# Mask pieces, squares and final loads issued in another order

## What was changed

Mask pieces 10 and 11 get a place in the third ring slot, which stands empty until the fourth narrow block, with semaphores of their own. They are issued right after piece 9, ahead of the third narrow block's weights, and ScalarE sums them one and two units earlier than before, each in a unit of its own. The pieces from 32 on are issued and summed in groups of 8, 16 and 8 behind jobs 5, 6 and 7, where it was 8 behind each of jobs 5 to 8. The 64 squares follow units 42, 44 and so on to 64 and then units 65 to 116, where it was units 58 to 121; the bias that they need is made ahead of pieces 12 to 15. In the final stage, the load of the second product's rows for tiles 8 to 10 (it waits for stores of the last jobs) moves behind the outputs of tiles 5 to 7; later ones stand behind the load of x1.

```diff
--- before.py
+++ after.py
@@ -253,7 +253,10 @@
 FIRST_UNIT = units_of("a", JA[0])
 
 
-SQUARES = {58 + n: n for n in range(4 * NT)}
+AHEAD = {5: (32, 8), 6: (40, 16), 7: (56, 8)}
+
+
+SQUARES = {42 + 2 * n if n < 12 else 53 + n: n for n in range(4 * NT)}
 
 
 def host_layouts(W, mask, baseW, gateW, loraA, loraB):
@@ -382,8 +385,9 @@
     def mpiece(q):
         if q < 8:
             return xT[:, 8 * D + q * 2048:8 * D + (q + 1) * 2048]
-        if q == 10:
-            return misc[:, 8320:10368]
+        if q in (10, 11):
+            z = 2 * SLOT + (q - 10) * 2048
+            return ring[:, z:z + 2048]
         return reg[:, (q % 2) * 2048:(q % 2 + 1) * 2048]
 
     wsum = reg[:, 0:1024].bitcast(F32)
@@ -425,7 +429,7 @@
 
     s_w = [sem(f"s_w{i}") for i in range(5)]; s_wa = sem("s_wa")
     s_n = [sem(f"s_n{i}") for i in range(NARROW)]
-    s_m = pair("s_m"); s_m10 = sem("s_m10"); s_lb = pair("s_lb")
+    s_m = pair("s_m"); s_mw = pair("s_mw"); s_lb = pair("s_lb")
     s_x = [sem(f"s_x{i}") for i in range(NT)]
     s_me = [sem(f"s_me{i}") for i in range(8)]
     s_st = [sem(f"s_st{i}") for i in range(4)]; s_id = sem("s_id")
@@ -465,12 +469,12 @@
     NPIECE = 64
 
     def piece_sem(q):
-        return s_me[q] if q < 8 else s_m10 if q == 10 else s_m[q % 2]
+        return s_me[q] if q < 8 else s_mw[q - 10] if q in (10, 11) else s_m[q % 2]
 
     def piece_count(q):
-        if q == 10:
+        if q in (10, 11):
             return 16
-        return 16 * (q // 2 - (4 if q % 2 == 0 and q > 10 else 3))
+        return 16 * (q // 2 - (4 if q > 11 else 3))
 
     def wait_mask(eng, q):
 
@@ -487,7 +491,7 @@
                 for q in range(q0, q0 + n):
                     if q in (8, 9):
                         g.wait_ge(c_wm, 1)
-                    if q >= 11:
+                    if q >= 12:
                         wait_mask(g, q - 2)
                     g.dma_start(mpiece(q), mk[q // 8][:, (q % 8) * 2048:
                                                       (q % 8 + 1) * 2048]
@@ -503,6 +507,8 @@
 
             def columns(c):
 
+                if c == 3:
+                    wait_mask(g, 11)
                 g.dma_start(wslot(c), wtn[c - 1]).then_inc(s_n[c], 16)
 
             def weights(item, dst, src):
@@ -551,9 +557,8 @@
                 token_rows(t)
             mask_of(8, 1)
             token_rows(NT - 1)
-            mask_of(9, 1)
+            mask_of(9, 3)
             columns(2)
-            mask_of(10, 2)
             mask_of(12, 4)
             columns(3)
             mask_of(16, 8)
@@ -561,12 +566,9 @@
             a_piece(JA[4], 1)
             mask_of(24, 8)
             a_piece(JA[5], 0)
-            made = 32
             for j in range(5, len(JA)):
                 a_piece(JA[j], 1)
-                if made < NPIECE:
-                    mask_of(made, 8)
-                    made += 8
+                mask_of(*AHEAD.get(j, (0, 0)))
                 if j + 1 < len(JA):
                     a_piece(JA[j + 1], 0)
             weights(AG_ITEM[0], wslot(AG_ITEM[0], KC * AGW), ag)
@@ -642,8 +644,12 @@
                     sy.wait_ge(c_mm, CNT.mm_of["b", PACE[t][0] * SW, PACE[t][1]])
                 if t == 0:
                     wait_store(sy, CNT.store_of["b", G0[-1]])
+                sy.dma_start(fx(t), x1s[t]).then_inc(s_fx[t % 3], 16)
+                if t < 8:
+                    load_z(t)
+
+            def load_z(t):
                 c = 0 if t < 8 else 2 * SW
-                sy.dma_start(fx(t), x1s[t]).then_inc(s_fx[t % 3], 16)
                 wait_store(sy, CNT.store_of["b", t])
                 sy.dma_start(fz(t)[:, c:], stg["b"][t][:, c:]
                              ).then_inc(s_z[t % 3], 16)
@@ -659,6 +665,8 @@
                                  fo(n)).then_inc(s_out[OUT[n][0]], 16)
                 if t + 3 < NT:
                     load_final(t + 3)
+                for r in ((8, 9, 10) if t == 7 else (t + 3,) if 7 < t < NT - 3 else ()):
+                    load_z(r)
             for n in range(2 * NT - 4, 2 * NT):
                 b, uses = OUT[n]
                 sy.wait_ge(s_out[b], 16 * (uses + 1))
@@ -846,7 +854,7 @@
             mask_sums(4)
             mask_sums(5)
             after = {1: [6, 7], CNT.mm_of["a", 0, 15]: [8], CNT.mm_of["a", NW, 12]: [9],
-                     CNT.mm_of["a", NW, 15]: [10, 11]}
+                     CNT.mm_of["a", NW, 13]: [10], CNT.mm_of["a", NW, 14]: [11]}
             for kind, job, tiles in steps():
                 if kind == "tg":
                     tg += 1
@@ -1251,24 +1259,22 @@
             masked(JA[1], 0)
             for t in range(2, NT):
                 centred(t)
+            v.wait_ge(c_xs, NT)
+            v.tensor_scalar(S("nm0", 0, NT), S("xs", 0, NT), -1.0 / D, None,
+                            ALU.mult).then_inc(c_nm, 1)
             mask_set(8, 4)
             masked(JA[2], 0)
             mask_of(12, 4)
             masked(JA[3], 0)
-            v.wait_ge(c_xs, NT)
-            v.tensor_scalar(S("nm0", 0, NT), S("xs", 0, NT), -1.0 / D, None,
-                            ALU.mult).then_inc(c_nm, 1)
             mask_of(16, 8)
             masked(JA[4], 0)
             masked(JA[4], 1)
             mask_of(24, 8)
             masked(JA[5], 0)
-            made = 32
             for j in range(5, 10):
                 masked(JA[j], 1)
-                if made < NPIECE:
-                    mask_of(made, 8)
-                    made += 8
+                if j in AHEAD:
+                    mask_of(*AHEAD[j])
                 masked(JA[j + 1], 0)
             between(0)
             between(1)
```

## What the kernel has to compute

```python
# x: (1, 16384, 4096) f32; weight, mask, base_W: 4096 x 4096
block_mask = mask.reshape(nb, 32, kb, 32).sum(axis=(1, 3)) > 0      # 32 x 32 blocks
w_masked = weight * repeat(block_mask)
x = x + layernorm(layernorm(x) @ w_masked.T)
h = layernorm(x)
logits = h @ gate_W.T                       # 28 experts, top 2, softmax
lora = lora_B(lora_A(h) * gates * 2.0)      # rank 8
x = x + layernorm(h @ base_W.T + lora)
```

## Baseline

| what | value |
| --- | --- |
| median of 3 runs | 2063.41 us |
| profiled execution, its time | 2059.52 us |
| its span, slowest core (all cores) | 2058.0 us (2043.0 to 2058.0) |
| TensorE matmul busy | 1919.0 us (93%) |
| VectorE busy, ScalarE busy | 761.0 us (37%), 534.1 us (26%) |
| granted TensorE clock, mean of the cores | 0.983 to 0.987 |
| TensorE waits for masked ring weights | 35.6 us in 3 waits, the longest 14.3 us |
| TensorE waits for base weights' DMA | 8.5 us in 2 waits, the longest 6.6 us |
| median time to landing, square and residual loads | 10.2 us |

### Its profile

The page is one execution under the profiler, slowest core; times in us unless marked ns, Lnnn a source line. Parts: engine busy times, 40 slices in busy tenths (PEclk is TensorE's granted clock), DMA queues, the critical chain, the costliest instruction groups (busy, mean ns, idle before and its releaser), DMA issues.

```text
span 2058.0 us, 27985 instructions; the slowest of 8 cores (2043.0 to 2058.0 us)
## 1 busy us (share of the span) xinstructions
PE 1919.0 (93%) x10406; PEld 1011.4 (49%) x10562; DVE 761.0 (37%) x1537; ACT 534.1 (26%) x1401; POOL 90.5 (4%) x170
## 2 busy tenths in 40 slices
PE   0697999999999899799999999999999999999896
PEld 0586885444444344344564444444456444444342
DVE  6575443332233248676077771000005132100155
ACT  0223222434243231222311232221121112211244
POOL 3100000000010000000000000000000000000000
PEclk9998999999999999899999999999999999999998
DMA  9998999997899978987759994355514988648895
GB/s 153 170 168 146 161 158 204 215 201 179 153 201 199 185 211 225 254 214 168 178 132 204 262 265 104 83 108 102 103 44 122 238 235 232 169 84 166 220 301 205
DMA packets 95606, 366.46 MB, mean 178 GB/s; under 512 B 10736, under 2 KB 45552, under 8 KB 77168
## 3 DMA queue, kind: packets, MB, share of 16 engines
q0 software_dynamic: 23904, 167.47, 48.5%
q1 hardware_dynamic: 32400, 165.72, 24.8%
q10 hardware_dynamic: 39168, 31.47, 4.9%
HBM read 450.30 MB, written 81.79 MB: 259 GB/s over the span
## 4 chain that ended last, share of the span: by engine, by line
PE 80%; DMA 12%; DVE 3%; issue 2%; ACT 1%; another core or an unknown queue 1%; DVEq 0%; SPq 0%; POOL 0%; ACTq 0%; POOLq 0%
PE ps L777 73%; DMA misc<-x 6%; PE ps L754 3%; PE ps L789 3%; DMA ring<-bw 2%; DMA x1s<-xT 2%; DMA misc<-wt 1%; PE ps L741 1%; DMA stga<-evs 1%; DVE xT L1117 1%; DMA xT<-stga 1%; DVE misc L1021 0%; DVE bst L1121 0%; DVE misc L1113 0%
## 5 line engine op out<-in xcount | busy, mean ns | idle before, releaser
L777 PE MATMUL ps<-ring,xT 128*128 128x512 bf16 (+1 forms) x7924 | 1599.4, 359 | 52.8 <-DVE ring L979 35.6
L777 PEld LDWEIGHTS ps<-ring,xT 128*128 128x128 bf16 x8064 | 789.3, 98 | 834.6 <-issue 55.0
L896 ACT ACTIVATE evs<-ps 128x512 bf16<-128x512 f32 (+1 forms) x272 | 147.6, 543 | 1037.1 <-PE ps L789 602.8
L777 PE MATMUL ps<-misc,xT 128*128 128x257 bf16 (+1 forms) x1015 | 173.8, 329 | 22.5 <-DMA xT<-xp 11.5
L954 DVE TENSOR_REDUCE msum<-reg 128x2 f32<-128x2048 bf16 x52 | 118.8, 2286 | 161.9 <-DMA reg<-mk 161.9
L898 ACT ACTIVATE ps<-ps 128x512 f32<-128x512 f32 (+1 forms) x288 | 155.8, 541 | 0.0
L777 PEld LDWEIGHTS ps<-misc,xT 128*128 128x128 bf16 x1024 | 101.2, 99 | 91.8 <-issue 23.1
L827 ACT ACTIVATE junk<-misc,sst 128x1024 bf16<-128x1024 f32 x64 | 73.5, 1148 | 238.3 <-DMA misc<-x 227.3
L979 DVE TENSOR_SCALAR ring<-ring,bm 128x512 bf16<-128x512 bf16 (+1 forms) x264 | 74.1, 359 | 163.8 <-DMA ring<-wtw 152.4
L1147 DVE COPY sst<-ps 128x28 f32<-128x28 f32 x16 | 3.0, 186 | 349.0 <-PE ps L754 348.9
L1217 DVE TENSOR_SCALAR misc<-xT,sst 128x2048 f32<-128x2048 bf16 x16 | 20.5, 1283 | 283.2 <-DMA y<-misc 283.1
(11 more groups left out here) (110 smaller groups left out, 629.3 us busy)
## 6 DMA issues: line engine op xcount, KB each, us to landing
misc<-x SPq DMA_DIRECT2D x128, 512.0 KB, 10.2
ring<-bw POOLq DMA_DIRECT2D x29, 2048.0 KB, 16.9
ring<-wtw POOLq DMA_DIRECT2D x15, 2048.0 KB, 24.5
reg<-mk POOLq DMA_DIRECT2D x55, 512.0 KB, 9.5
y<-misc SPq DMA_DIRECT2D x24, 1024.0 KB, 12.1
xT<-xp POOLq DMA_DIRECT2D x32, 512.0 KB, 79.2
xT<-stga SPq DMA_DIRECT2D x16, 1024.0 KB, 12.5
x1s<-xT SPq DMA_DIRECT2D x16, 1024.0 KB, 18.6
```

The source lines that it names most:

```text
L777: ins = pe.matmul(b[:, 0:ow], lhsT(t, k), w[:, (k - k0) * sw:(k - k0) * sw + ow], start=(k == 0), stop=(k == KC - 1 and not low))
L896: sc.activation(out, p, AF.Copy, accum_out=acol[:, col:col + 1])
```

## On the chip

Run time went down by 1.2%.

The kernel takes 2037.58 us (median of 4 runs) beside 2062.76 us for the kernel before (4 runs): ratio 0.9882, 95% interval 0.9853 to 0.9911, some 25 us less. The profiled execution took 2036.34 us with a span of 2034.8 us on its slowest core, now core 6. In some executions, and in all those of the last two experiments, the cores of one die show a lower granted clock (in the last two cores 4 to 7, 0.975 to 0.982 in the profiled executions beside 0.986 to 0.992); mean spans over several executions leave such cores out, the last two experiments are judged by cores 0 to 3, and the medians are over all executions.

The account below looks back on a forecast made before the run. TensorE was taken to bound the kernel, busy 1919.0 of 2058.0 us. Savings of 10 + 8 + 7 + 3 = 28 us, about 25 kept, gave 2063.4 - 25 = 2038 us, between 2026 and 2053.

Parts of the forecast that it names:

- the wait ahead of the third narrow block: TensorE's 13.34 us wait before 201.87 us; pieces 10 and 11 summed sooner bring mask, weights and TensorE about 10 us earlier.
- the waits near 700 and 850 us: TensorE's 7.99 us before 710.19, all 8 taken through earlier masking; 14.27 us before 852.49, 7 taken through earlier squares.
- the wait for the last base weights: At the end, longest wait 6.6 us; outputs 6 and 7 leaving earlier should save 3 us.
- 3 us had been kept back for the other cores: Other cores, up to 15 us shorter than the slowest, may lose less, so 28 us became about 25.
- thinner traffic beside the load: At the last base weights, outputs 6 and 7 leaving earlier thin the traffic beside that load; 3 us taken.
- the buffer that ScalarE waits for: Ahead of the sums of pieces 10 and 11, a 17.58 us store freed ScalarE's buffer; the gain holds unless the previous buffer is late.
- The way to the other side: Twelve more square loads in the third and fourth narrow blocks delay masked weights; about 2070 us, slower by over 0.2%: 0.05.

Follow-up runs that it names:

- the last two experiments: Mask groups and squares both put back in the changed kernel, 2062.53 us; final order alone in the kernel before, 2067.46 us; kernel before there 2086.85 us.

## Afterwards

### Why the time was foretold well and its parts were not

The time came out as foretold, 2038 us and 2037.58 measured, and the forecast that it would be faster by about 25 us held. The sum behind it did not hold. It took 10 us from the wait ahead of the third narrow block, 8 and 7 us from the waits near 700 and 850 us, and 3 us from the wait for the last base weights. The first three were too large by some 15 us together and the last too small by 7; 3 us had been kept back for the other cores, and the spans shrank by 2.5 us more than the waits. The errors nearly cancelled, so the close hit on the time is in good part luck.

**The main cause is the order of the final loads and outputs, and the prediction gave it the smallest term, 3 us.** In the kernel before, SyncE stood for 158.8 us in a wait for stores of the last jobs (core 0) and could issue the y stores of tiles 6 and 7 only afterwards, together with row loads for tiles 9 and 10, just as GpSimd issued the last base weights. Seven such transfers of 768 KB to 1 MB overlapped the load of these weights, it took 23.48 us on core 0, and TensorE waited for it 6.56 to 13.67 us, mean 10.1 us a core. With the outputs ahead of that wait the same load takes 14.2 us and the wait is gone on every core. With the old order alone put back into the changed kernel the mean wait is 10.16 us again, the mean span over the cores is 12.9 us longer and the time 2044.35 us. As the only change to the kernel before, the new order removes that wait, leaves the others, and makes the mean span of the four cores compared 13.2 us shorter; the whole change is worth some 23 us of mean span. The mechanism was named in the prediction, thinner traffic beside the load. What failed is the size of this term, read off one core: the slowest core showed a wait of 6.6 us, the smallest of the eight, and half of that was taken, where the wait went whole and measured 10.1 us a core. Whether the y stores or the row loads weigh more was not tried. The Trainium skill, page "DMA: Bandwidth & Descriptors", section "Issuing engines are not separate DMA queues", says that transfers started by SyncE, ScalarE and GpSimd share the same 16 DMA engines and interleave. The traces agree: a load issued by GpSimd lasted 23.48 or 30.14 us beside SyncE's transfers and 14.2 us without them.

**The third narrow block: 10 us foretold, 5.2 measured.** The idea was that the mask pieces would be summed sooner, and the mask and TensorE would follow. The pieces were: on core 0 the mask is made at 190.09 us in place of 198.01. That is 7.9 us and not 10, for a store still holds ScalarE ahead of the last sums (15.97 us, to 186.10 us). And the two pieces were moved ahead of that block's own weights in the same queue: these landed at 186.3 us before and land at about 194.3 now, 4.2 us after the mask. The wait went from 13.71 to 8.48 us a core, and the weights end it. The prediction named the buffer that ScalarE waits for, and not what the pieces push back in the queue. With the pieces put behind the weights again the weights land at 185.5 us, and the wait is 15.48 us a core; a later wait shrinks by 2.3 us, and the mean span grows by 5.3 us. The slowest core's time, 2038.52 us, does not show these 5 us.

**The waits near 700 and 850 us: 8 + 7 us foretold, 4.8 measured in net** (9.1 us a core before, 4.2 after). The prediction read the two waits on core 0, 7.99 and 14.27 us; the mean over the cores is 5.36 and 3.73, since four cores had no wait near 850 or 950 us at all. And it counted the mask pieces and the squares as two gains. They are one: with only the old groups of mask pieces put back the two waits sum to 2.2 us a core (time 2032.68 us), with only the squares put back to 0.9 (2031.15 us), with both put back to 8.6. Both relieve the same stretch, and the change that has both overshoots. The new groups put eight more mask pieces ahead of the seventh block's weights, and the squares that start sooner load beside the pieces and weights ahead of these: on core 6 GpSimd issues the seventh block's first half at 618.51 us, with the old groups put back at 596.88 and with the squares put back at 608.31. So on cores 0, 1, 4 and 6 TensorE waits 1.8 to 7.8 us near 650 us for weights that were in time before. With the squares back where they were, these weights are masked at 630.73 us in place of 644.33 on core 6; with either part put back, no core waits near 650 us. Step by step, how the early squares delay these weights is not shown.

**The way to the other side** was that the early square loads would delay the next jobs' masked weights by more than the waits give back. It priced them at 20 to 28 us each; on core 6 the seven issued from 235 to 300 us took 8.8 us in the median. The delay is real, and the new wait near 650 us is its cost: 2.6 us a core, where a time of 2070 us would have asked for some 30 more than forecast. On core 6 the weights are masked at 644.33 us, 25 us later than before (619.15), and TensorE loses 5.37 us, because the slack ahead takes up most of it.

**The rest of the span.** In the profiled executions the waits shrink by 19.8 us a core, the spans by 22.3. What is left fits the clock after a wait: on core 0 of the kernel before the granted clock was 0.72 (between its levels of 1.2 and 2.4 GHz) from 1939.5 to 1945 us, right after the idle 6.56 us, and 1.00 in the 7 us that follow; the first 16 matmuls took 5.10 us there and 3.45 us a little later. By this estimate (5.10 - 3.45 us) a wait removed gave back some 1.7 us more than itself in that place. That this makes up all of the difference is worked out from these rows and was not tried by itself. They are, from the chain of waits of the kernel before:

```profile
1939.55 5.10 PE ps L777 x16
...
1952.41 3.45 PE ps L777 x16
```

and the stretches (busy and count by engine, then the granted clock, DMA share and GB/s):

```profile
1939.50:1945.00 5.50, 5.45 (x18) 2.26 (x20) 0.00 (x0) 0.00 (x0) 0.00 (x0) 0.72 0.81 340
1945.00:1952.00 7.00, 6.95 (x33) 3.11 (x33) 2.81 (x19) 1.29 (x4) 0.00 (x0) 1.00 0.00 1
```

### What to carry to other kernels

Where an engine that issues stores and loads in one order stands in a long wait, ready stores pile up behind it and start together when it ends; look at what else is loaded in that moment, and send what is ready ahead of the wait. Read each wait on all cores before it is priced: the slowest core's longest wait was not the one that the cores had in common. And two repairs of the same stretch do not add; before a load is moved ahead in a queue, ask what it pushes back there.

### What the runs showed that was not expected

The last base weights, 2 MB, land in 13.4 to 15.9 us over the cores when little else runs and in 23.5 to 30.6 us beside SyncE's stores and row loads of 768 KB to 1 MB. Two parts of the change, each of which looked like a gain of 7 or 8 us on the slowest core, could each be taken out at no measured loss (2032.68 us without the new mask groups and 2031.15 us without the earlier squares, beside 2037.58, with overlapping intervals of the ratios), while taking out both brought the waits back (0.9 and 2.2 us a core with one taken out, 8.6 with both).
